# Two projections in place of six: one key tile for all head groups, queries with the other groups' rows zero

## The diff under test

The columns of the query and key weights are put in another order, so that one projected key tile holds, in each block of 32 partitions, 8 channels of the four heads that have this place in their groups, one of each group. The scores of group 0 and 1 take the same 32 partitions of keys and a query tile in which the rows of the other groups are zero: ScalarE makes the one of group 0 from PSUM by a scale of 0 or 1 for each partition, GpSimd the one of group 1 (`own_q1`). The projections `k0`, `q0`, `k1`, `q1` and their weights go. Keys and queries are first copied to SBUF with their bias, and the bfloat16 parts are made from these copies. The rows written to scratch are permuted by the transfer, the first two key parts in two transfers each. The query halves of the stacks are issued by ScalarE, the first maxima by SyncE ahead of the stacks, and all lists of steps are in a new order.

```diff
-    "pe": ("warm.14 mods.0 xt warm.3 k q k0 q0 mods.1 gates s1.0 s1.1 s1.2 s1.3 k1 s1.4 s1.5 q1 s1.6 s1.7 max.0.0 v s1.8"
-           " s1.9 s1.10 fill.3.2 s1.11 s1.12 s1.13 fill.3.3 s1.14 fill.3.1 max.0.1 s1.15 s1.16 s1.17 s2.0 s2.1 fill.3.0"
...
+    "pe": ("warm.14 mods.0 xt warm.3 k gates mods.1 q v s1.0 s1.1 s1.2 s1.3 fill.3.3 s1.4 s1.5 fill.3.1 s1.6 max.0.0 s1.7"
+           " s1.8 s1.9 s1.10 s1.11 s1.12 fill.3.2 s1.13 s1.14 s1.15 max.0.1 fill.3.0 s1.16 s1.17 s1.18 s2.0 max.1.0 s2.1"
...
-    "dve": ("zeros.0 zeros.1 zeros.2 xstat.0 xstat.1 cond xn.0 xn.1 mods.0 h1T.1 zeros.3 rep krest qrest k0 qlow mods.1"
-           " centre s1.0 s1.1 s1.2 s1.3 gates s1.4 s1.5 s1.6 s1.7 s1.8 s1.9 s1.10 s1.11 s1.12 s1.13 s1.14 s1.15 s1.16 s1.17"
...
+    "dve": ("zeros.0 zeros.1 xstat.0 cond xstat.1 xn.0 rep mods.0 xn.1 zeros.2 h1T.1 zeros.3 k mods.1 gates krest s1.0"
+           " qrest s1.1 s1.2 s1.3 qlow s1.4 s1.5 s1.6 s1.7 s1.8 s1.9 s1.10 s1.11 s1.12 s1.13 s1.14 s1.15 centre s1.16 s1.17"
...
-    "act": ("zeros.0 zeros.1 cond zeros.2 zeros.3 h1T.0 khi qhi kmid qmid q0 gates k1 q1 max.0.0 send.0.0 v max.0.1"
-           " send.0.1 s2.0 s2.1 s2.2 max.1.0 s2.3 s2.4 s2.5 max.1.1 s2.6 s2.7 s2.8 max.2.0 s2.9 s2.10 s2.11 s2.12 max.3.0"
...
+    "act": ("zeros.0 zeros.1 cond h1T.0 gates khi q0 q qhi v kmid zeros.2 qmid zeros.3 max.0.0 stack.0 max.0.1 stack.2"
+           " stack.3 s2.0 stack.1 s2.1 s2.2 s2.3 max.1.0 s2.4 s2.5 s2.6 s2.7 max.1.1 s2.8 s2.9 s2.10 s2.11 s2.12 s2.13"
...
-    "pool": ("prepare xstd.0 xstd.1 klow centre msplit.0.0 rows wd gamma v bias.0 msplit.0.1 bias.1 residual msplit.1.0"
...
+    "pool": ("prepare xstd.0 xstd.1 klow rows msplit.0.0 v q1 msplit.0.1 msplit.1.0 sel.0 sel.1 centre gamma msplit.1.1"
...
-    "sp": ("stack.0 stack.2 stack.1 stack.3 maxima.1.0 maxima.1.1 maxima.2.0 maxima.3.0 maxima.2.1 maxima.3.1 store.0"
...
+    "sp": ("maxima.0.0 stack.0 stack.3 stack.2 maxima.0.1 stack.1 maxima.1.0 maxima.1.1 maxima.2.0 maxima.3.0 maxima.2.1"
+           " maxima.3.1 store.0 store.1"),
...
+        def send_stack(queue, a, g):
+
+            stack, scr, slot = {"k": (k_stack, k_scr, P * T), "q": (q_stack, q_scr, 0)}[a]
+            queue.wait_ge(zeros_ready, 2 * G)
+            queue.wait_ge(scr_written[a], 16 * (K_SLOTS if a == "k" else PARTS))
+            rows = bass.AP(scr.tensor, GH * g * T, [[H * T, PARTS * DH], [slot, PARTS], [1, GH * T]])
+            queue.dma_start(stack[0:KROWS, GH * g:GH * (g + 1), :], rows).then_inc(stacked[g], 16)
...
-                    if a == "q":
-                        sp.dma_start(q_scr[s], parts[:, s, :]).then_inc(scr_written[a], 16)
-                    elif s < PARTS - 1:
-                        sp.dma_start(k_scr[s:s + PARTS + 1:PARTS].rearrange("s p t -> p s t"),
-                                     parts[:, s, :].unsqueeze(1).to_broadcast([P, 2, T])).then_inc(scr_written[a], 16)
-                    else:
-                        sp.dma_start(k_scr[s], parts[:, s, :]).then_inc(scr_written[a], 16)
+                    scr = q_scr if a == "q" else k_scr
+                    slots = (s, s + PARTS) if a == "k" and s < PARTS - 1 else (s,)
+                    for slot in slots:
+                        rows = bass.AP(scr.tensor, P * T * slot, [[T, GH], [GH * T, P // GH], [1, T]])
+                        sp.dma_start(rows, parts[:, s, :]).then_inc(scr_written[a], 16)
+
             def stack(g):
 
-                sp.wait_ge(zeros_ready, 2 * G)
-                for a, stack, scr, slot in (("k", k_stack, k_scr, P * T), ("q", q_stack, q_scr, 0)):
-                    sp.wait_ge(scr_written[a], 16 * PARTS)
-                    rows = bass.AP(scr.tensor, GH * g * T, [[H * T, PARTS * DH], [slot, PARTS], [1, GH * T]])
-                    sp.dma_start(stack[0:KROWS, GH * g:GH * (g + 1), :], rows).then_inc(stacked[g], 16)
+                send_stack(sp, "k", g)
...
+            def own_q1():
+
+                pool.wait_ge(q_ready, 1)
+                nc.gpsimd.tensor_scalar(q_own[1][:, :], q_all[:, :], own1, None, ALU.mult).then_inc(own_ready[1], 1)
...
             def project_q0():
-                act.wait_ge(proj_made, 4)
-                nc.scalar.activation(q0[:, :], q0_bank[:, :], ACT.Identity, bias=bq0).then_inc(q0_ready, 1)
-
-            def high(a, made, src, bias, parts):
-                act.wait_ge(proj_made, made)
-                nc.scalar.activation(parts[:, 0, :], src[:, :], ACT.Identity, bias=bias).then_inc(part_ready[a], 1)
-
-            def project_1(a, dst, ready):
-                act.wait_ge(proj_made, 5 if a == "k" else 6)
-                src, bias = (k_bank, bk1) if a == "k" else (q_bank, bq1)
-                nc.scalar.activation(dst, src[:, :], ACT.Identity, bias=bias).then_inc(ready, 1)
+                act.wait_ge(proj_made, 2)
+                nc.scalar.activation(q_own[0][:, :], q_bank[:, :], ACT.Identity, scale=own0, bias=bq0).then_inc(own_ready[0], 1)
+
+            def project_q():
+                act.wait_ge(proj_made, 2)
+                nc.scalar.activation(q_all[:, :], q_bank[:, :], ACT.Identity, bias=bq).then_inc(q_ready, 1)
+
+            def high(a, ready, src, parts):
+                act.wait_ge(ready, 1)
+                nc.scalar.activation(parts[:, 0, :], src[:, :], ACT.Copy).then_inc(part_ready[a], 1)
...
-            def project_k0():
-                dve.wait_ge(proj_made, 3)
-                nc.vector.tensor_scalar(k0[:, :], k0_bank[:, :], bk0, None, ALU.add).then_inc(k0_ready, 1)
-
-            def rest_of(a, src, bias, parts, rest):
+            def project_k():
+                dve.wait_ge(proj_made, 1)
+                nc.vector.tensor_scalar(k_all[:, :], k_bank[:, :], bk, None, ALU.add).then_inc(k_ready, 1)
+
+            def rest_of(a, src, parts, rest):
                 dve.wait_ge(part_ready[a], 1)
-                nc.vector.scalar_tensor_tensor(rest[:, :], src[:, :], bias, parts[:, 0, :], ALU.add, ALU.subtract).then_inc(rest_ready[a], 1)
+                nc.vector.tensor_tensor(rest[:, :], src[:, :], parts[:, 0, :], ALU.subtract).then_inc(rest_ready[a], 1)
...
-                    pe.wait_ge(k0_ready, 1)
-                    pe.wait_ge(q0_ready, 1)
-                if g == 1:
-                    pe.wait_ge(k1_ready, 1)
-                    pe.wait_ge(q1_ready, 1)
+                    pe.wait_ge(k_ready, 1)
+                if g < PAIR:
+                    pe.wait_ge(own_ready[g], 1)
...
-                            q, k = q_spread[g][32 * h:32 * (h + 1), P * qt:P * (qt + 1)], k_spread[g][32 * h:32 * (h + 1), 0:w]
+                            q, k = q_own[g][32 * h:32 * (h + 1), P * qt:P * (qt + 1)], k_all[32 * h:32 * (h + 1), 0:w]
...
-QKV = {"wk0": C, "wq0": C, "wk": C, "wq": C, "wv": C}
-LATE = {"wk1": C, "wq1": C, "ident_bf": P // 2, "causal": P // 2, "after": PARTS - 1, "bv": C, "gate": 2 * C, "mod2": 2 * C, "wo": C, "router": E, "gamma": C, "beta": C, "bo": C,
+EARLY = {"cond": 1, "bq": 1, "bk": 1, "bq0": 1, "own0": 1, "own1": 1, "pad": 10, "ident": P, "mod": 2 * C}
+QKV = {"wk": C, "wq": C, "wv": C}
+LATE = {"ident_bf": P // 2, "causal": P // 2, "after": PARTS - 1, "bv": C, "gate": 2 * C, "mod2": 2 * C, "wo": C, "router": E, "gamma": C, "beta": C, "bo": C,
...
-    by_dim = np.arange(C).reshape(H, DH).T.reshape(-1)
-
-    def spread(w, g):
-        wide = np.zeros((w.shape[0], GH, P // GH), w.dtype)
-        wide[:, :, 0:DH] = w[:, GROUP * g:GROUP * (g + 1)].reshape(w.shape[0], GH, DH)
-        return wide.reshape(w.shape[0], P)
+    by_row = np.arange(C).reshape(G, GH, DH).transpose(1, 2, 0).reshape(-1)
+    own = [(np.arange(P) % G == g).astype(np.float32) for g in range(PAIR)]
...
```

More of the change, by code:

```diff
@@ L92 @@
 MASKED_UNITS = len(S2_UNITS) - 1
-EXACT_AT = len(S2_UNITS) - 3
 GU_BANK = [0, 1, 0, 1, 0, 1, 2, 0, 1, 2]
@@ L171, in block_kernel @@
         mod_bank, v_bank, late_bank = s1_bank[2], pv_bank[0], pv_bank[1]
-        k0_bank, q0_bank, k_bank, q_bank = s1_bank[0], s1_bank[1], s2_bank[0], s2_bank[1]
+        k_bank, q_bank = s2_bank
         y_bank, yg_bank = pv_bank, [pv_bank[0][:, HC:2 * HC], s2_bank[1][:, 0:HC]]
@@ L191, in block_kernel @@
         cond, ident, mod_w = (field(early_sb, EARLY, n) for n in ("cond", "ident", "mod"))
[L192 to L195, removed]
+        bq, bk, bq0, own0, own1 = (field(early_sb, EARLY, n) for n in ("bq", "bk", "bq0", "own0", "own1"))
+        wq, wk, wv = (field(qkv_sb, QKV, n) for n in ("wq", "wk", "wv"))
+        gate_w, mod_w2, wo, w_router, gamma, beta, bo, bv, after = (
+            field(late_sb, LATE, n) for n in ("gate", "mod2", "wo", "router", "gamma", "beta", "bo", "bv", "after"))
         ident_bf, causal, pick = (field(late_sb, LATE, n).bitcast(BF16) for n in ("ident_bf", "causal", "pick"))
@@ L216, in block_kernel @@
         h1T = sb("h1T", [P, T])
-        q0, k0 = sb("q0", [P, T]), sb("k0", [P, T])
+        q_all, k_all = sb("q_all", [P, T]), sb("k_all", [P, T])
+        q_own = [sb(f"q_own{g}", [P, T]) for g in range(PAIR)]
```

(43 more changed lines are left out.)

## The program it belongs to

```python
x = L0_attn_x                                   # (8, 512, 128)
mod = (_silu(L0_c) @ L0_wmod).reshape(L0_c.shape[0], 6, 1, -1)
sa, ca, ga, sb, cb, gb = (mod[:, 0], mod[:, 1], mod[:, 2], mod[:, 3], mod[:, 4], mod[:, 5])
...
h = _layernorm(x, axis=-1) * (1 + ca) + sa
# in attention:
q = split_heads(h @ Wq + bq)                    # 16 heads of 8
k = split_heads(h @ Wk + bk)
v = split_heads(h @ Wv + bv)
att = jnp.einsum('bhtd,bhsd->bhts', q, k) * (1.0 / math.sqrt(Dh))
att = jax.nn.softmax(jnp.where(causal[None, None], att, -jnp.inf), axis=-1)
o = jnp.einsum('bhts,bhsd->bhtd', att, v)
y = layernorm(o @ Wo + bo) * gamma + beta
...
x = x + ga * y
h = _layernorm(x, axis=-1) * (1 + cb) + sb
x = x + gb * (routed_experts(h) + shared_expert(h))
```

## Where the time went without the edit

| what | value |
| --- | --- |
| median of 3 runs | 92.34 us |
| profiled execution: its own time, span of its slowest core | 91.59 us, 89.9 us |
| granted TensorE clock, every core | 1.0 |
| TensorE busy (share of the span) | 81.4 us (91%) |
| VectorE busy | 62.7 us (70%) |
| ScalarE busy | 44.6 us (50%) |
| GpSimd busy | 32.5 us (36%) |
| DMA moved | 6.54 MB |
| chain that ended last: TensorE, DMA, VectorE, ScalarE | 64%, 14%, 11%, 5% |

### Profiler output for the unedited kernel

The page is one execution under the profiler, slowest core; times in us unless marked ns, Lnnn a source line. Parts: engine busy times, 40 slices in busy tenths (PEclk is TensorE's granted clock), DMA queues, the critical chain, the costliest instruction groups (busy, mean ns, idle before and its releaser), DMA issues.

```text
span 89.9 us, 1847 instructions; the slowest of 8 cores (88.6 to 89.9 us)
## 1 busy us (share of the span) xinstructions
PE 81.4 (91%) x602; PEld 45.8 (51%) x602; DVE 62.7 (70%) x247; ACT 44.6 (50%) x94; POOL 32.5 (36%) x65
## 2 busy tenths in 40 slices
PE   5998998998997999899999997997998977999870
PEld 1335356343544434554445563553476836897660
DVE  4776699997896578994999922006408699788950
ACT  4993284342002512986697779858553432233200
POOL 6833033479998621036215570332500402000000
PEclk9999999999999999999999999999999999999999
DMA  0979979326777730000000000000000000000202
GB/s 8 238 197 307 318 277 252 75 86 157 97 197 218 191 124 0 0 3 10 6 0 0 10 0 0 3 7 4 0 0 0 0 0 0 7 0 0 58 0 58
DMA packets 3585, 6.54 MB, mean 73 GB/s; under 512 B 344, under 2 KB 2616, under 8 KB 3576
## 3 DMA queue, kind: packets, MB, share of 16 engines
q1 hardware_dynamic: 3402, 6.20, 26.3%
q10 hardware_dynamic: 174, 0.22, 0.8%
HBM read 5.06 MB, written 1.31 MB: 71 GB/s over the span
## 4 chain that ended last, share of the span: by engine, by line
PE 64%; DMA 14%; DVE 11%; ACT 5%; issue 2%; POOL 1%; DVEq 0%; ACTq 0%
PE s_bank L878 12%; PE pv_bank L921 12%; PE s_bank L898 10%; PE s_bank L990 9%; DMA q_stack<-max_rows 9%; PE s_bank L1026 6%; DMA x_in<-x 5%; PE s_bank L837 5%; DVE s_bank L679 3%; PE pv_bank L959 2%; PE misc L936 2%; DVE stats_x L589 2%; PE misc L930 1%; POOL rstd_x L427 1%; DVE mean_var_x L593 1%
## 5 line engine op out<-in xcount | busy, mean ns | idle before, releaser
L679 DVE CUSTOM_DVE_ANT_0 s_bank<-s_bank,causal_row 128x128 f32<-128x128 f32 (+3 forms) x60 | 27.5, 526 | 4.6 <-PE s_bank L878 4.6
L533 ACT ACTIVATE probs<-s_bank 128x512 f32<-128x512 f32 x40 | 22.0, 594 | 11.3 <-PE s_bank L898 11.0
L898 PE MATMUL s_bank<-q_stack,k_stack 128*128 128x256 bf16 (+1 forms) x96 | 13.8, 255 | 1.2 <-DMA q_stack<-max_rows 0.6
L461 POOL TENSOR_SCALAR_AFFINE_SELECT probs<-probs 128x512 f32<-128x512 f32 x15 | 9.4, 635 | 8.2 <-ACT probs L533 8.1
L921 PE MATMUL pv_bank<-probs,v_aug 128*32 128x256 f32 (+1 forms) x192 | 12.3, 352 | 0.0
L990 PE MATMUL s_bank<-h2T,ffn_sb 128*128 128x256 f32 x40 | 10.3, 388 | 1.1 <-DVE probs L759 1.1
L898 PEld LDWEIGHTS s_bank<-q_stack,k_stack 128*128 128x128 bf16 x96 | 7.0, 97 | 7.3 <-issue 4.5
L679 DVE DVE_READ_ACCUMULATOR2_ANT row_max<- 128x1 f32 x64 | 9.1, 142 | 0.0
L990 PEld LDWEIGHTS s_bank<-h2T,ffn_sb 128*128 128x128 f32 x40 | 7.0, 190 | 2.3 <-DVE probs L759 1.4
L574 ACT ACTIVATE tanh_g<-s_bank 128x256 f32<-128x256 f32 x10 | 3.8, 383 | 8.4 <-PE s_bank L990 7.5
L793 PE MATMUL pv_bank<-ones 128*128 128x512 bf16 x17 | 6.7, 571 | 1.0 <-POOL neg_half L465 1.0
(11 more groups left out here) (134 smaller groups left out, 124.6 us busy)
## 6 DMA issues: line engine op xcount, KB each, us to landing
k_stack<-k_scr SPq DMA_DIRECT2D x4, 288.0 KB
q_stack<-q_scr SPq DMA_DIRECT2D x4, 288.0 KB
ffn_sb<-ffn SPq DMA_DIRECT2D x1, 960.0 KB, 10.9
late_sb<-late SPq DMA_DIRECT2D x1, 901.0 KB, 8.4
k_scr<-k_parts SPq DMA_DIRECT2D x2, 256.0 KB, 3.8
q_scr<-q_parts SPq DMA_DIRECT2D x3, 128.0 KB, 3.5
qkv_sb<-qkv SPq DMA_DIRECT2D x1, 320.0 KB, 5.0
x_in<-x SPq DMA_DIRECT2D x2, 128.0 KB, 4.0
```

The costliest lines, as they stand in the source:

```text
L461: nc.gpsimd.affine_select(out=view, in_=view, compare_op=ALU.is_ge, fill=0.0, base=0, pattern=[[0, GH], [1, P]], channel_multiplier=-1).th ...
L533: nc.scalar.activation(probs[:, 512 * n:512 * (n + 1)], s2_bank[n % S2_BANKS][:, :], ACT.Exp, scale=SCALE).then_inc(exp_done, 1)
L679: inst = nc.vector.tensor_tensor_reduce(out=src, in0=src, in1=causal_row[:, T - w:T], scale=1.0, scalar=MASKED, op0=ALU.add, op1=ALU.max, ...
L898: inst = nc.tensor.matmul(dst[:, at:at + P * nq], k_stack[:, hh, P * kt:P * (kt + 1)], q_stack[:, hh, P * qt:P * (qt + nq)], start=not mas ...
```

## Timing with the edit

Slower: a run takes 10.7% more time than it did.

The changed kernel takes 102.06 us (median of 4 runs, 101.1 to 102.79 us), the kernel before 92.2 us on the same chip: a ratio of 1.107, 95% interval 1.092 to 1.121. It is 9.9 us slower. The spans of its eight cores are 95.0 to 100.1 us in the profiled execution, and every core shows a mean granted clock of 0.86 to 0.93, where before it was 1.0.

A forecast was written before the change was run, and what follows sets the result against it. After the first scores it took VectorE's 46 reductions, then TensorE, as the bound, passing on 1.2 us plus 0.8 us of the late projections: 2.0 us gained, 90.3 us predicted, range 88.2 to 92.7 us.

The forecast's parts named there:

- I expect that stack about 3 us later, near 20.5 us: First key stack's issue, 17.53 us before: delayed to near 20.5 us by key copies, ScalarE's read-outs and VectorE making gates first.
- the strongest way to the other side: Late scratch writes and four ScalarE-issued transfers push all stacks back 4 us; second scores no earlier, kernel 93.0 us.
- First scores about 1.2 us earlier: Start of first scores: two projections ahead of them fall away (1.8 us), gate matmuls take back 0.7 us.
- 8.24 us in which TensorE waits for the first row of maxima: Wait before the second scores, the maxima queued among stack transfers; sending them ahead of the stacks should end it early.
- The second scores start near 25.5 us: Start of second scores: near 25.5 us instead of 28.4 us, 2.9 us earlier, with group 0's query half near 22 us.
- 1.2 + 0.8 = 2.0 us: Whole kernel's gain: 1.2 us from earlier first scores plus 0.8 us, part of the two late projections.
- ScalarE's four transfer issues: Transfers issued between ScalarE's own operations: with late scratch writes, could push all groups' stacks back by 4 us.

## Looking back

### Why the prediction was wrong

**The main cause.** The change writes its scratch rows with a block of 4 as the outermost dimension, and each write then keeps to about 4 of the 16 DMA engines: share 0.27, about 90 GB/s, for 1.05 MB. The first key stack is issued at 24.9 to 27.2 us in place of 17.5 to 18.2 us, and TensorE stands idle behind it. The kernel before with these writes alone went from 91.47 to 101.31 us, ratio 1.106, where the whole change has 1.107. As many writes over 128 rows took 92.31 us. The other way round, the changed kernel with each write over 128 rows (the same bytes, but its scores mix channels, so that it serves to measure and not as a repair) took 94.58 us against 92.11 us: 7.3 of the 9.9 us are gone. A kernel with right results in the new order of rows and 128 rows outermost was not measured.

**The step that failed: "I expect that stack about 3 us later, near 20.5 us".** The prediction added up the copy ahead of the splits and ScalarE's new order, and took for granted that a write is as fast as before. It even named late scratch writes as the strongest way to the other side, but sized it at 4 us and the kernel at 93.0 us; the stack came some 7.4 us later on the five cores that had kept their clock until then, and 9.7 us later on the slowest core, where half the clock around 11 us had delayed the projections as well. From the first scratch write to the first key stack it is 6.2 us before (core 3) and 12.7 us in the changed kernel (core 2). The rest of the estimate was sound: with the writes over 128 rows the changed kernel issued the first key stack at 20.6 to 21.3 us on seven of eight cores. The diff showed the 4, and had one taken it for the number of engines, the page before allowed an estimate: its best slices move some 310 GB/s, a quarter of that is 78 GB/s, and 1.05 MB at 78 GB/s is 13.5 us, about twice the 6.2 us that the writes had.

**A term that was missing: the clock.** The prediction had none. In the kernel before with the four-block writes, TensorE was busy 0.48 us of the 5 us ahead of 32 us, and then had the half clock, 1.2 GHz, for the next 10 us, with 33 matmuls done. Sixteen matmuls on ones in that gap kept the clock at 1.00, let 63 matmuls through, and took the kernel to 96.82 us against 92.11 us (1.052). Of the 9.8 us, then, about 4.7 are the wait and about 5.0 the clock behind it: a wait ahead of a stretch that is bound by TensorE was paid about twice here. The Trainium skill, page "TensorE: Matmul & The Clock Gate", section "HAM oscillation — how this bites in real kernels", describes the same pattern, matmuls that wait for DMA and resume at half clock; these two runs agree with it. How the loss of the whole change divides into wait and clock was not measured; on five of its cores the clock fell ahead of the idle stretch already.

**"First scores about 1.2 us earlier": over-sized.** On the five cores of the changed kernel that had kept their clock until then, the first scores start at 13.6 to 13.8 us, and before at 13.7 to 14.3 us over all cores: some 0.3 us. (The prediction's own terms, 1.8 less 0.7, give 1.1 us.) The new list of VectorE puts the clearing of a stack ahead of the second half of the modulated tokens, which every projection waits for. Core 2 of the changed kernel:

```profile
9.07 0.91 DVE L660 MEMSET k_stack<- 64x1024 f32 x1 [0.27 <-issue]
...
10.02 0.55 DVE L633 TENSOR_SCALAR h1T<-pv_bank,mod_cols 128x256 f32<-128x256 f32 x1
...
10.71 2.04 PE L838 MATMUL s_bank<-h1T,qkv_sb 128*128 128x512 f32 x2 [0.88 <-DVE h1T L633]
```

The transposes had ended at 9.18 us, so 0.7 us or so went there. On cores 2, 5 and 7 the clock was at half from about 10.4 to 13.8 us, and their first scores came at 15.8 to 16.1 us. Whether the memset brought that on was not tried.

**"8.24 us in which TensorE waits for the first row of maxima": misread.** In the kernel before that transfer takes 8.24 us, but TensorE works meanwhile: it is busy 7.29 of these 8.24 us, and its own wait for the maxima is 0.56 us. Sending them earlier could win that, and at most what three groups of matmuls on ones in between (some 0.8 us each) leave free. Core 3, the stretch of this transfer (length, busy time of PE, PEld, DVE, ACT, POOL, then clock, DMA share, GB/s):

```profile
20.16:28.40 8.24, 7.29 (x45) 3.33 (x43) 6.42 (x30) 0.97 (x2) 7.94 (x11) 1.00 0.70 164
```

and the first matmul behind it in the timeline:

```profile
28.45 0.61 PE L898 MATMUL s_bank<-q_stack,k_stack 128*128 128x256 bf16 x4 [0.56 <-DMA q_stack<-max_rows]
```

**"The second scores start near 25.5 us": missed even without the slow writes.** With the writes over 128 rows they started at 27.2 to 29.9 us, and at 27.0 to 28.5 us in the kernel before. The stacks were issued 3 us later, and the earlier sending of the first row of maxima won no more than that back. The second row of maxima then still went behind three key stacks and took 4.5 to 8.4 us on seven cores. From 26 to 36 us TensorE was idle for up to 3.6 us in that kernel, in the kernel before for up to 0.6 us; what this costs at the end was not measured.

**"1.2 + 0.8 = 2.0 us" of gain: seen only on cores that kept the clock.** With the writes over 128 rows, two cores kept 1.000 and took 87.0 and 86.6 us, where the eight cores of the kernel before took 88.6 to 89.9 us: about the 2 us that was forecast. The other six had means of 0.907 to 0.981, took 90.1 to 93.1 us, and set the time: 94.58 us against 92.11 us (1.027). That the clock is what separates the six from the two fits every core, but is argued from their spans; 20 added matmuls made most cores keep it, brought these to 88.6 to 90.6 us and the kernel to 94.23 us (the kernel before: 92.28 us), and so neither proved it nor gave the gain. Of the whole loss, 7.3 us are shown to go with the shape of the writes, and the last 2.5 us are not settled further.

**ScalarE's four transfer issues: no measurable part.** With them back on SyncE the changed kernel took 100.92 us against 91.47 us (1.101, interval 1.090 to 1.111), although the second scores then started at 33.0 and not at 37.5 us.

### What to carry to other kernels

When a change touches the access pattern of a transfer, look at the outermost dimension of both sides before anything else: 128 rows and 4 blocks of 32 rows are the same bytes and nearly the same source line, and cost 92.31 and 101.31 us here. A DMA share that stands at a flat fraction (0.27) with transfers queued is the sign. And when a chain delays the input of a stretch that is bound by TensorE, price the idle time twice, once as a wait and once as half clock behind it (here 4.7 and 5.0 us), and ask whether work that was taken away had kept the clock up; whether the four projections had is open here.

### What the runs showed of the hardware that was not expected

The granted clock also fell while TensorE's rows show it busy. In the changed kernel it was at half from some moment between 22 and 25 us on, ahead of the idle stretch, on five cores (0, 2, 4, 5 and 7); on cores 1, 3 and 6 it fell only in it, at 29 to 32 us. This is core 2, still 8 us ahead of its idle stretch:

```profile
24.00:28.00 4.00, 4.00 (x20) 1.99 (x19) 2.30 (x10) 0.00 (x0) 0.40 (x2) 0.50 0.26 90
```

What it did before that was scores on 32 of 128 rows and a few matmuls on ones; the kernel before (core 3) had two projections over 128 rows at 15.6 and 17.5 us and its values at 19.6 us, which the change makes at 14.8 us on core 2. With the writes over 128 rows it fell so early on core 0 alone, at about 22 us, and on five others at 30 to 35 us, where TensorE waits for stacks and maxima. Which of this the clock answers to is open. The same program on eight cores thus lost the clock at different moments, and the spans spread over 95.0 to 100.1 us, where the kernel before had 88.6 to 89.9 us. The kernel before is not free of it: in one of its executions one core had a mean clock of 0.929 and took 96.5 us, the other seven 88.4 to 90.3 us; and with eight writes over 128 rows one core had a mean of 0.911 and took 97.7 us, the other seven 88.8 to 89.5 us, with no late stack in it.
